# Layer 1's biases in a tile and a transfer of their own, and another wait ahead of layer 1's weights

**Profiler page.** The page is one execution under the profiler, slowest core; times in us unless marked ns, Lnnn a source line. Parts: engine busy times, 40 slices in busy tenths (PEclk is TensorE's granted clock), DMA queues, the critical chain, the costliest instruction groups (busy, mean ns, idle before and its releaser), DMA issues.

```text
span 569.8 us, 12426 instructions
## 1 busy us (share of the span) xinstructions
PE 424.7 (75%) x3159; PEld 391.5 (69%) x3159; DVE 400.5 (70%) x1687; ACT 390.3 (69%) x933; POOL 355.6 (62%) x371
## 2 busy tenths in 40 slices
PE   1677776666666666620069999899999989998993
PEld 1566655555555555620059999899999979998992
DVE  3598987888888887653027777677777767777773
ACT  1458867776666677631058878788888868887881
POOL 5022377888888888776505666566663656666765
PEclk9988877777777777765569999999999999999997
DMA  6598863333333511115864667847432473485361
GB/s 199 182 303 281 295 135 114 119 116 112 119 112 113 159 59 65 68 61 170 304 199 127 187 213 209 273 137 208 136 106 83 124 245 105 133 265 175 117 211 35
DMA packets 66567, 90.79 MB, mean 159 GB/s; under 512 B 11345, under 2 KB 48887, under 8 KB 66496
## 3 DMA queue, kind: packets, MB, share of 16 engines
q1 hardware_dynamic: 55296, 67.67, 39.4%
q0 software_dynamic: 10112, 21.27, 11.0%
q10 hardware_dynamic: 1088, 1.07, 0.6%
HBM read 119.64 MB, written 36.27 MB: 274 GB/s over the span
## 4 chain that ended last, share of the span: by engine, by line
PE 44%; POOL 24%; issue 14%; DMA 8%; DVE 5%; ACT 4%; SPq 1%; POOLq 0%; DVEq 0%; ACTq 0%
PE bank L840 17%; POOL rows_by_first L536 10%; POOL rows_by_second L536 9%; PE pair L818 9%; PE hid_a L818 8%; DMA rows_by_second<-pay 3%; PE bank L807 3%; PE bank L829 2%; DMA wexp<-split_weights 2%; DMA raw<-in_L_ffn_W_dram 2%; POOL rstd L515 2%; PE bank L767 1%; PE bank L743 1%; POOL out_dram L563 1%; ACT pay L599 1%
## 5 line engine op out<-in xcount | busy, mean ns | idle before, releaser
L840 PE MATMUL bank<-hid_split,wexp 128*128 128x256 f32 x936 | 129.7, 287 | 2.7 <-DMA wexp<-split_weights 1.3
L563 POOL DMA_INDIRECT part_by_second<-sc,xall x78 | 84.7, 1086 | 66.1 <-DVE sc L1138 54.2
L840 PEld LDWEIGHTS bank<-hid_split,wexp 128*128 128x128 f32 x936 | 115.6, 189 | 3.6 <-DMA wexp<-split_weights 1.9
L563 POOL DMA_INDIRECT out_dram<-sc,xall x78 | 83.4, 1070 | 50.1 <-DVE sc L1138 35.5
L1119 DVE TENSOR_TENSOR hid_split<-ex,hid_split 128x512 fp32r<-128x512 f32 x156 | 100.1, 683 | 4.9 <-ACT hid_split L688 4.9
L688 ACT CAST hid_split<-ex 128x512 fp32r<-128x512 f32 x156 | 90.0, 640 | 0.0
L1110 DVE TENSOR_SCALAR sc<-bank,wexp 128x256 f32<-128x256 f32 x78 | 37.7, 484 | 60.9 <-PE bank L840 60.9
L536 POOL DMA_INDIRECT rows_by_first<-pay x64 | 67.2, 1051 | 18.3 <-issue 16.6
L668 ACT ACTIVATE ex<-hid_a,wexp 128x256 f32<-128x256 f32 x156 | 61.2, 476 | 20.7 <-PE hid_a L818 20.3
L536 POOL DMA_INDIRECT rows_by_second<-pay x64 | 61.6, 962 | 21.2 <-issue 21.2
L668 ACT ACTIVATE ex<-pair,wexp 128x256 f32<-128x256 f32 x156 | 61.2, 475 | 16.5 <-PE pair L818 16.4
(11 more groups left out here) (152 smaller groups left out, 849.3 us busy)
## 6 DMA issues: line engine op xcount, KB each, us to landing
wexp<-split_weights SPq DMA_DIRECT2D x78, 514.0 KB
wexp<-split_weights SPq DMA_DIRECT2D x78, 512.5 KB
xall<-rows_by_first SPq DMA_DIRECT2D x39, 260.0 KB, 2.8
adj_sb<-in_adj_dram SPq DMA_DIRECT2D x16, 512.0 KB, 5.2
split_weights<-wexp SPq DMA_DIRECT2D x8, 1024.0 KB, 5.7
xall<-rows_by_second SPq DMA_DIRECT2D x39, 132.0 KB, 2.1
xall<-part_by_second SPq DMA_DIRECT2D x39, 128.0 KB, 2.1
xall<-in_x_dram SPq DMA_DIRECT2D x16, 256.0 KB, 3.8
```

The source lines that it names most:

```text
L563: pool.indirect_dma_start(out=dram[:, :], out_offset=bass.IndirectOffsetOnAxis(ap=in_row(n, c, pos, 1).bitcast(I32), axis=0), in_=yw[:, n ...
L840: last = pe.matmul(ps_yT[:, 0:SLOTS], weight(weight_slot(n), 1, wpart, c).bitcast(F32R), hid_split[:, n % 2, hpart, c].bitcast(F32R), star ...
```

**Timings so far.**

| | before |
|---|---|
| time, median of 3 runs | 572.05 us (569.46 to 574.25) |
| profiled execution: its time, its span | 571.83 us, 569.8 us |
| TensorE busy, of the span | 424.7 us (75%) |
| the same, from 303 to 550 us, read in stretches of 13 us | 10.86 to 13.00 us each, 13.00 in 12 of 19 |
| the 12 layer 2 matmuls of a tile, in the chain of waits | 1.41 to 1.45 us |
| one conditional weight issue of SyncE, the median of 156 | 84 ns |
| conditional weight transfers | 2 for each of 75 tiles, register work for them from 294.9 to 552.3 us |
| TensorE's longest wait for weights | 1.3 us, the layer 2 weights at 364.77 us |

**Task.**

```python
xt = x.reshape(N, D)                       # 8192 tokens x 128
top_p, top_idx = jax.lax.top_k(probs, 2)
weights = top_p / top_p.sum(axis=-1, keepdims=True)
xe = xn[None] * ln_g[:, None, :] + ln_b[:, None, :]
h = gelu(jnp.einsum('end,edh->enh', xe, W1) + b1[:, None, :])   # H = 512
y = jnp.einsum('enh,ehd->end', h, W2) + b2[:, None, :]
out = (weights[:, :, None] * sel).sum(axis=1)     # sel: the two chosen experts' rows of y
```

**Patch.** Layer 1's four bias columns get a tile of their own and a third conditional transfer per tile (128 partitions x 4 numbers), issued in the step after the one that issues the tile's layer 1 weights. Layer 1's weights are then exactly 1,024 columns, and their transfer waits for the old tile's last layer 1 matmul (hid_ready); the biases' transfer waits for its gelu. Gelu waits for the biases' semaphore.

```diff
--- before.py
+++ after.py
@@ -256,6 +256,7 @@
             return rows[:, n % RSLOTS, at:at + width]
 
         wexp = sb("wexp", [P, WSLOTS, 2, LCOLS])
+        bias1 = sb("bias1", [P, WSLOTS, HC])
 
         def weight(u, layer, part, c=None):
             at, width = (part * H, H) if c is None else (part * H + c * P, P)
@@ -280,7 +281,7 @@
             "dest_made", "dest_next", "sent0_0", "sent0_1", "sent1_0", "sent1_1",
             "dve_a1", "dve_a2", "dve_b1", "dve_b2", "dve_c1", "dve_c2",
             "count_ready", "shift2_made", "dve_plan", "tile_plan_made", "plan_T", "plan_made", "pads_at", "pads0_written", "pads1_written",
-            "w1_in0", "w1_in1", "w1_in2", "w2_in0", "w2_in1", "w2_in2",
+            "w1_in0", "w1_in1", "w1_in2", "b1_in0", "b1_in1", "b1_in2", "w2_in0", "w2_in1", "w2_in2",
             "var1_made", "var2_made", "rstd1_made", "rstd2_made", "seen_final", "wa2_made",
             "xT_ready", "x_high_made", "x_split_made", "hid_high_made", "hid_split_made", "hid_ready", "gelu_made",
             "yT_ready", "yT_made", "y_ready", "yw_made", "y_sent0", "y_sent1", "y_sent2", "y_sent3", "bfold_ready", "bfold_read")}
@@ -404,13 +405,24 @@
                     cond = (word % (2 * E)) >= E
 
                     if layer == 0:
-                        sp.wait_ge(s["gelu_made"], 2 * (n - WSLOTS + 1))
+                        sp.wait_ge(s["hid_ready"], 2 * (n - WSLOTS + 1))
                     else:
                         sp.wait_ge(s["yT_made"], n - WSLOTS + 1)
-                width = LHALF + (HC if layer == 0 else 1)
+                width = LHALF + (0 if layer == 0 else 1)
                 sp.dma_start(wexp[:, weight_slot(n), layer, 0:width],
                              w_dram[bass.ds(word % E, 1), layer, :, 0:width].rearrange("a p c -> p (a c)"),
                              cond=cond).then_inc(s[f"w{layer + 1}_in{weight_slot(n)}"], 16)
+
+            def load_bias(n):
+
+                word = sp.snap(words[n % HELD])
+                cond = None
+                if n >= WSLOTS:
+                    cond = (word % (2 * E)) >= E
+                    sp.wait_ge(s["gelu_made"], 2 * (n - WSLOTS + 1))
+                sp.dma_start(bias1[:, weight_slot(n), :],
+                             w_dram[bass.ds(word % E, 1), 0, :, LHALF:LHALF + HC].rearrange("a p c -> p (a c)"),
+                             cond=cond).then_inc(s[f"b1_in{weight_slot(n)}"], 16)
 
             def block_of(n, kind):
 
@@ -432,6 +444,7 @@
                 look_up(n)
             for n in range(WSLOTS):
                 load_weights(n, 0)
+                load_bias(n)
                 load_weights(n, 1)
             for u in range(2):
                 sp.wait_ge(s[f"sent0_{u}"], 16 * TS * (STEPS // 2))
@@ -451,6 +464,7 @@
                 if WSLOTS <= r + 1 < TILES:
                     load_weights(r + 1, 0)
                 if WSLOTS <= r:
+                    load_bias(r)
                     load_weights(r, 1)
                 pad = r // 2
                 if r % 2 and pad < 2 * E:
@@ -660,13 +674,13 @@
 
             def gelu(n, half):
                 if half == 0:
-                    act.wait_ge(s[f"w1_in{weight_slot(n)}"], 16 * (n // WSLOTS + 1))
+                    act.wait_ge(s[f"b1_in{weight_slot(n)}"], 16 * (n // WSLOTS + 1))
                     if n >= 2:
                         act.wait_ge(s["hid_split_made"], 2 * (n - 1))
                 act.wait_ge(s["hid_ready"], 2 * n + half + 1)
                 for c in range(half * PB, half * PB + PB):
                     last = act.activation(hid[:, n % 2, c], ps_hid[n % 2][:, c // PB, bass.ts(c % PB, SLOTS)],
-                                          ACT.Gelu, bias=wexp[:, weight_slot(n), 0, LHALF + c:LHALF + c + 1])
+                                          ACT.Gelu, bias=bias1[:, weight_slot(n), c:c + 1])
                 last.then_inc(s["gelu_made"], 1)
 
             for r in range(LAST + 1):
```

**Effect.** Run time went up by 5.5%.

The changed kernel takes 604.42 us as the median of 4 runs (603.64 to 606.77), against 573.15 us before, now the median of 4 runs (569.46 to 576.47). The ratio is 1.0554, with a 95% interval of 1.048 to 1.0628: some 31 us slower. (The ratios here are estimated from the single runs and can differ a little from the quotient of two medians.) The profiled execution took 603.64 us, and its span is 601.6 us, 31.8 more than before.

What follows compares the result with a forecast made beforehand. SyncE was to set the pace instead of TensorE: 257 us of steps less 19 us of waits is 238 us of work, plus 58 us for 75 issues makes 296, 39 us more; predicted 611 us, range 594 to 628.

Steps and rivals of the forecast that it cites:

- What bounds the tiles: TensorE at 3.28 us per tile, SyncE's step 3.03 us; with a third issue 3.7 us or more, so SyncE sets the pace.
- The price of an issue: On SyncE's queue, a third conditional issue per tile costs 0.64 us if skipped, 0.89 us if it moves data.
- their mix: 75 added issues on SyncE cost 48 us if all are skipped, 67 us if none is; 58 us taken.
- The waits that go: Some 19 us of waits in SyncE's 257 us of steps, which a queue that is behind would no longer have.
- Late biases: Later biases also hold up gelu, but this should be hidden behind SyncE's slower pace; no size given.
- The earlier transfer of layer 1's weights: Layer 1's transfer no longer waits for gelu; little gained, as that wait is 9.5 us in all on a queue running ahead.

**Why the prediction was right, and where its sum was off.**

**The cause.** Each of 75 tiles needs a third conditional issue on SyncE, and SyncE had hardly any time left: it worked 231.4 of the 257.4 us that the tiles' steps took. The new issue added 49.9 us of work, the queue gave back 18.1 us of waiting, and the steps lasted 31.8 us longer, which is the growth of the span. With that issue alone added to the kernel before, into a tile that no engine reads, the time was 604.50 us; the whole change takes 604.42. So the issue is enough for all of the loss, though nothing reads what it brings.

**What bounds the tiles: right.** The prediction had TensorE at 3.28 us per tile, SyncE close behind at 3.03 per step, and SyncE in the lead with a third issue. The step became 3.65 us where nothing is reloaded, and where TensorE has no lead left its tiles follow at that step, two of them in 7.31 us. The pace is not an even one, though: TensorE still does single tiles in 3.28 us while it has a lead to use up, and most of its loss comes in lumps, around the tiles whose weights really move: with the third issue alone, layer 1's matmuls waited 22.8 us in 12 times, up to 4.4 us.

**The price of an issue: right; their mix: off.** It was put at 0.64 us where skipped and 0.89 where data move, and measured at 0.63 and 0.88. For 75 issues the prediction took 58 us, the middle between none and all of them transferring. The queue's work grew by 49.9 us: only 14 of the biases' 75 later issues show the 0.33 us or so of a transfer, and 61 x 0.63 + 14 x 0.88 is 51 us. That term, some 8 us too large, is what made the forecast 39 us slower instead of the 31 to 32 measured. The transfers could have been counted in the trace of before, where 28 of the 150 conditional issues move data, 14 per layer.

**The waits that go: close in size, in part by luck.** 19 us were expected to go, as all of SyncE's waits for gelu and for layer 2's results ahead of weights. Of these 13.7 went: 5.3 us were left, 2.3 of them for layer 2's results, 2.0 for the layer 1 matmuls that took gelu's place as the condition, and 1.0 for gelu ahead of the biases. Another 4.4 us went from waits that the prediction had not counted, those for outputs and partial sums to be stored (7.0 us before, 2.6 after). Together they make 18.1 of 26.0.

**Late biases: right that they are hidden.** ScalarE's wait of 58.5 us for biases is the largest new wait of the profile, and the prediction expected something of the kind to be covered by the queue's pace. With the biases issued a step earlier that wait was gone, and the kernel took 606.65 us, no less than the 604.42 with it. A label in the list of waits names the place where a lag becomes visible, not its cause: with the issue alone, the lag showed up at TensorE's layer 1 matmuls, for the same time.

**The earlier transfer of layer 1's weights: right that it is worth little.** With layer 1's weights waiting for gelu as before, and all else changed, the kernel took 606.18 us (604.28 to 607.39), against 603.64 to 606.77 with the earlier wait. A queue that is behind finds the condition met most of the time either way: it waited 3.8 us for gelu in that kernel, and 2.0 for the last matmul in the changed one. The waits for gelu were 9.5 us before the change.

**Register work or the transfer.** With a fixed address and no condition, so that expert 0's biases move for every tile but no registers are used, the third issue cost 0.38 us per step instead of 0.62, and the kernel took 593.44 us. The 11 us that this saves are a net figure and not the price of the register work, as the 61 transfers that were skipped now move, and their issues take 0.34 us instead of 0.08. What is left need not be the queue's work alone: it grew by 27.9 us over the kernel before, but the queue's waits, 26.0 us before, shrank by only 6.9. ScalarE waited 48.2 us for biases in that kernel, and the biases' transfers take up to 5.78 us in its chain of waits, so biases that land late may have a share in its 593.44 us, which the runs do not separate.

The Trainium skill says, on the page "DMA: Bandwidth & Descriptors" in the section "Issuing engines are not separate DMA queues", that spreading DMAs over several engines saves only the sequencer's time to initiate them, "which is usually small relative to the DMA itself". For weights that move the trace agrees: 0.88 us of the queue's time, beside 4.63 us for such a transfer in the chain of waits of the kernel with the third issue alone. For a skipped one it is not small: it took 0.63 us of the queue's time to issue and 0.07 us to signal, and the 75 issues, 61 of them skipped, cost the kernel 31 us.

**What to carry to other kernels.**

An engine that only issues transfers can be the bound though its busy time reads as nothing: measure its step from one recurring issue to the next in the timeline, and hold it against the step of the engine that computes. Where address and condition are computed for it, a transfer of four numbers per partition cost the queue as much here as one of 512 KB, 0.88 us to the next issue, and one that is skipped still cost 0.63; so splitting one transfer in two is paid there first. Ahead of such a split, count the steps' work and waits on the queue. The waits are the most that it can give back, and it may give back less: of 26.0 us of waiting 18.1 went where the work grew by 49.9 us, and only 6.9 where it grew by 27.9 with the address fixed.

**What the runs showed of the hardware.**

A conditional transfer that the chip skips is not free for the engine that issues it: 0.63 us per issue on SyncE in this kernel, of which the issue instruction itself is 0.08, and its signal comes 0.07 us after the issue. One that moves data takes 0.33 to 0.34 us for the instruction and 0.88 us to the next issue, for four numbers per partition as for 512 KB. An unconditional transfer from a fixed address took less of the queue, 0.38 us per step in all, though it moves its data every time.
